# Turning attention outputs by 36-column products, and a shorter lead for the maxima at level 0

### Which function is being tuned?

```python
scores = jnp.einsum('bhqd,bhkd->bhqk', q, k) / hd ** 0.5
attn = jax.nn.softmax(scores, axis=-1)
o = jnp.einsum('bhqk,bhkd->bhqd', attn, v).transpose(0, 2, 1, 3).reshape(B, S, D)
```

### What was edited?

`turn_out` no longer transposes 128x128 four times. It multiplies the same outputs, as weights, with 36 columns of the identity: those numbered 32m to 32m+8. The four results stand side by side in 144 columns of the bank, and the copy that follows reads them contiguously, where it picked 9 of every 32 before. This holds in all three attention loops. Besides, the attention of level 0 calls the loop with a lead of 2 groups in place of 3.

```diff
@@ attention_loop
     oT = c.ps[:, 7, :]
+    USED = 4 * (HD + 1)
+    used_columns = c.ident[:, :].rearrange("p (m n) -> p m n", n=32)[:, :, 0:HD + 1]
@@ turn_out
                 for g in range(G):
-                    last = nc.tensor.transpose(c.ps[:, ring.bank(i, n), g * P:(g + 1) * P], at.oTs[:, g * P:(g + 1) * P], c.ident[:, :])
+                    last = nc.tensor.matmul(c.ps[:, ring.bank(i, n), g * USED:(g + 1) * USED], at.oTs[:, g * P:(g + 1) * P], used_columns,
+                                            start=True, stop=True)
                 last.then_inc(s2_ready, 1)
@@ empty
                 if name == "out":
                     act.wait_ge(heads_ready, i)
-                    nc.scalar.activation(at.out[:, :, :], bank.rearrange("p (h n) -> p h n", n=32)[:, :, 0:HD + 1], ACT.Copy).then_inc(s2_read, 1)
+                    nc.scalar.activation(at.out[:, :, :].rearrange("p h n -> p (h n)"), bank[:, 0:G * USED], ACT.Copy).then_inc(s2_read, 1)
@@ l0_attention
-        attention_loop(c, at, 3, keys_placed=keys_placed)
+        attention_loop(c, at, 2, keys_placed=keys_placed)
```

### What did one profiled run look like?

The page is one execution under the profiler, slowest core; times in us unless marked ns, Lnnn a source line. Parts: engine busy times, 40 slices in busy tenths (PEclk is TensorE's granted clock), DMA queues, the critical chain, the costliest instruction groups (busy, mean ns, idle before and its releaser), DMA issues. The chain is left out here.

```text
span 3793.2 us, 127348 instructions
## 1 busy us (share of the span) xinstructions
PE 3169.5 (84%) x54136; PEld 2068.2 (55%) x54136; DVE 2935.6 (77%) x3631; ACT 2527.9 (67%) x4874; POOL 594.6 (16%) x1629
## 2 busy tenths in 40 slices
PE   2999999659998798555587589999999999999538
PEld 1666666425555576122345356666666666666424
DVE  5999999538885212799547499999999999999553
ACT  1899999527778343433123179999999999999522
POOL 0000001023211000266000011111111111111210
PEclk7999999859999899799788689999999999999759
DMA  4000000130000000342018755555555555555310
GB/s 121 9 8 9 8 10 6 42 78 12 12 7 3 18 17 15 131 148 78 6 45 233 193 123 123 134 119 130 125 128 128 120 133 120 135 121 131 92 30 11
DMA packets 190763, 295.10 MB, mean 78 GB/s; under 512 B 87922, under 2 KB 119994, under 8 KB 189142
## 3 DMA queue, kind: packets, MB, share of 16 engines
q1 hardware_dynamic: 185238, 275.64, 28.5%
q10 hardware_dynamic: 2608, 6.37, 0.8%
q0 software_dynamic: 2352, 4.99, 0.5%
HBM read 224.83 MB, written 53.35 MB: 73 GB/s over the span
## 5 line engine op out<-in xcount | busy, mean ns | idle before, releaser
L889 ACT ACTIVATE channels_qk<-psum 128x512 f32<-128x512 f32 x3842 | 2060.3, 595 | 257.4 <-PE psum L718 221.3
L957 DVE TENSOR_REDUCE l2f_chunk_max<-psum 128x2 f32<-128x1024 f32 x1144 | 1323.5, 1217 | 79.3 <-PE psum L694 72.8
L957 DVE TENSOR_REDUCE chunk_max<-psum 128x2 f32<-128x1024 f32 (+2 forms) x832 | 916.3, 1156 | 100.4 <-PE psum L694 55.3
L694 PE MATMUL psum<-l2f_k_parts,l2f_q_parts 48*128 48x512 bf16 x2288 | 696.8, 388 | 42.0 <-DVE l2f_chunk_max L957 31.0
L718 PE MATMUL psum<-l2f_q_parts,l2f_k_parts 51*128 51x128 bf16 x8968 | 706.1, 217 | 3.6 <-issue 3.6
L736 PE MATMUL psum<-channels_qk,l2f_v_and_ones 128*9 128x128 f32 x17920 | 698.4, 274 | 12.1 <-issue 11.1
L694 PE MATMUL psum<-k_parts,q_parts 48*128 48x512 bf16 (+3 forms) x1664 | 427.6, 384 | 101.8 <-DMA q_parts<-q_rows_dram 70.6
L718 PEld LDWEIGHTS psum<-l2f_q_parts,l2f_k_parts 51*128 51x128 bf16 x8968 | 482.1, 94 | 34.8 <-ACT channels_qk L889 25.9
L736 PE MATMUL psum<-channels_qk,v_and_ones 128*9 128x128 f32 x12544 | 494.2, 276 | 0.9 <-ACT channels_qk L889 0.5
L718 PE MATMUL psum<-q_parts,k_parts 51*128 51x128 bf16 x6272 | 433.3, 219 | 32.8 <-DMA q_parts<-minus_max_rows 12.1
L736 PEld LDWEIGHTS psum<-channels_qk,l2f_v_and_ones 128*9 128x9 f32 x17920 | 386.2, 90 | 119.3 <-issue 24.1
(11 more groups left out here) (488 smaller groups left out, 3126.1 us busy)
## 6 DMA issues: line engine op xcount, KB each, us to landing
l2f_k_parts<-l2f_k_parts_dram SPq DMA_DIRECT2D x588, 192.0 KB, 3.7
l2f_v_and_ones<-expert_v_dram SPq DMA_DIRECT2D x144, 288.0 KB
l1a_bc_rows<-ssm_rows_dram SPq DMA_DIRECT2D x32, 512.0 KB, 4.6
expert_v_dram<-l2f_v_and_ones SPq DMA_DIRECT2D x8, 1152.0 KB, 9.4
channels_qk<-ssm_rows_dram SPq DMA_DIRECT2D x16, 512.0 KB
l2f_q_parts<-l2f_gathered_q_parts SPq DMA_DIRECT2D x444, 16.0 KB
k_parts<-k_rows_dram ACTq DMA_DIRECT2D x32, 192.0 KB, 7.0
q_parts<-q_rows_dram SPq DMA_DIRECT2D x64, 96.0 KB, 2.5
```

The lines of the kernel that those rows point to most:

```text
L694: last = nc.tensor.matmul(c.ps[:, 2 * (n % 2) + j, 0:width], at.q[64 * j:64 * j + ROWS, tile % SLOTS, pair, :], kx(tile)[64 * j:64 * j + R ...
L889: nc.scalar.activation(at.prob[:, s % 4, j, 0:kts, :].rearrange("p k q -> p (k q)"), c.ps[:, ring.bank(i, n), 0:kts * 2 * P], ACT.Exp, sca ...
L957: v.tensor_reduce(at.mx[:, 4 * g + 2 * pp:4 * g + 2 * pp + 2, chunk], c.ps[:, 2 * (n % 2):2 * (n % 2) + 2, 0:span.width(tile, chunk)], X, ...
```

### What were the times without the change?

| | before |
|---|---|
| median of three runs | 3803.92 us (3802.51 to 3805.05) |
| the profiled execution, its own time | 3794.94 us |
| its span in the profile | 3793.2 us |
| TensorE (PE) busy | 3169.5 us, 84% |
| VectorE (DVE) busy | 2935.6 us, 77% |
| ScalarE (ACT) busy | 2527.9 us, 67% |
| GpSimd (POOL) busy | 594.6 us, 16% |
| mean granted clock of TensorE | 0.922 |
| attention of level 0, 150 to 300 us: PE, DVE, ACT busy | 147.50, 147.18, 140.74 of 150 us |
| routed attention, 2400 to 3400 us: PE, DVE, ACT busy | 985.37, 956.51, 927.20 of 1000 us |

### What happened to the run time?

The kernel now needs 0.62% more time.

The changed kernel is slower. Its median is 3829.31 us (3826.41 to 3836.65, five runs) against 3803.92 us (3801.53 to 3813.96, five runs) of before: ratio 1.0062, 95% interval 1.0044 to 1.0080, about 25 us.

What follows compares the result with a forecast made beforehand. Score reduction on VectorE and matmuls on TensorE, nearly balanced, were taken to bound the attention loops, with each tile's turn on the path. Gains of 8 us (turn) and 6.5 us (lead) made 14.5 us: 3789.5 us, range 3780 to 3799.

Steps and rivals of the forecast that it cites:

- What sets the pace: Attention loops: VectorE's score reduction and TensorE's matmuls nearly balance; turning outputs, 0.59 us once a tile, idles VectorE 0.70 us.
- The price of a product: Output turn: 0.11 to 0.12 us per f32 product, about 0.45 us for four, gaining 0.14 us a tile.
- How often: Tiles whose turn gains: 16 at level 0, 35 routed and half of 16 causal, 59 in all.
- the first term: Output turn in all three attention loops: 59 tiles gain 0.14 us each, 8 us in total.
- The lead: Level 0 prologue: one group of maxima less saves 9.2 us; 1 and 1.5 to 2 come back, net 6.5.
- The strongest way to slower: Level 0: maxima 0.5 us late in 63 later groups lose 31 us, ending about 3815 us; given little chance.

### Why was the prediction wrong?

The prediction was 3789.5 us, 14.5 us faster than before, in a range from 3780 to 3799 us; measured were 3829.31 us against 3803.92, 25.4 us slower. The main cause is the turning of the outputs by f32 products, 1.01 us per tile in place of the 0.59 us of transposes.

**What sets the pace: right.** The prediction said that score reduction and matmuls are nearly in balance in the attention loops, and that the turning of the outputs idles VectorE once a tile. It does, and at level 0 so strictly that every 0.1 us of a turn is 0.1 us of waiting: the turn took 0.20 us with bf16 products, 0.59 with transposes and 1.01 with f32 products, and VectorE waited 0.32, 0.70 and 1.12 us behind it. Whole tiles took 37.32, 37.70 and 38.13 us, and in the routed loop 38.42, 38.81 and 39.23 us. In the causal loop a longer turn cost as much, but the shorter one of bf16 gave back only 0.22 of 0.39 us.

**The price of a product: the step that failed, and the main cause.** The prediction took 0.11 to 0.12 us for a f32 product with 128x128 weights, so 0.45 us for four, a gain of 0.14 us per turn. It got this from 3.8 us of TensorE for "thirty-two products". They are sixteen: the projection that follows the loop issues one product for each of 16 token tiles, and the profile counts 32, because an f32 product is two pairs of load and matmul. Per product it is 0.24 us, and four make 0.95 us. Measured: 8 loads and 8 matmuls per turn, 0.97 us of loads, a turn of 1.01 us in place of 0.59. Over 67 turns that is 28 us, and with this turn alone, the lead as before, the kernel took 3831.54 us, 27 us more than before. A transpose is a single pair, with a load of 140 ns where a product's is 192. So the change swapped four pairs with cheap loads for eight with dearer ones, and saved only streaming, which the loads mostly cover: with all 128 columns a turn took 1.09 us, 0.08 more than with 36.

The Trainium skill bears on both halves. "TensorE: Matmul & The Clock Gate", section "Terms", says that TensorE's load and matmul have a transpose mode that is 4 times as fast for FP32. The trace agrees in direction, not in size, for this shape: 0.59 us for four transposes against 1.09 us for four products of the same 128 columns, 1.8 times. "FP8 and Floating Point Precision", section "TensorE Precision Notes", has true FP32 taking four passes through the array. The profile lists two pairs of load and matmul per product; whether a pair holds two passes it does not show.

A row that would have told it stood among those read before the prediction: the products of probabilities and values of one step, which are 2 x 2 x 2 = 8 in the code and f32, appear as x16 in the timeline.

**How often: undersized.** The prediction counted the causal turns half, 59 in place of 67. They count in full: with the f32 products and the lead as before, five causal tiles at a clock of 1.00 took 125.88 us in place of 123.77, 0.42 us more each. The whole causal loop grew by 8.2 us, 1.5 more than 16 such turns; its start ran longer at the low clock, with 0.82 granted from 50 to 100 us into the loop against 0.89 before. With the right price and this count the first term is 28 us of loss, in place of 8 us of gain.

**The lead: right in direction and nearly in size.** Predicted were 6.5 us of net gain: 9.2 less in the prologue, 1 back for a group that now has maxima, 1.5 to 2 back for the exposed transfer of the first maxima. With the shorter lead and the transposes kept, level 0's loop became 5.95 us shorter in the trace. The first tile was done 7.1 us earlier and the last two gave 1.2 us back. The prediction had 8.3 us for a group without maxima, which no row shows; in the kernel before, 36 exponentials at the end of the loop took 17.78 us, so the 16 of a group take 7.9, and against 9.3 with maxima that is 1.4 back. VectorE's wait after the prologue rose from 0.26 to 2.94 us, 2.7 us where 1.5 to 2 were allowed, and the transfer is only a part of it: in the changed kernel it landed at 95.67 us, 0.35 us after the prologue's last maximum, and the first scores with the maximum taken off started at 96.73 us. The rest of the wait was not taken apart. The whole kernel's median fell by 5.2 us, with an interval (0.9972 to 1.0007) that does not exclude zero. The danger that the prediction named, maxima late in every group, did not come: no wait for their transfer shows between 160 and 660 us.

**The sum.** 28 us of loss and 6 us of gain make 22 us; the three loops show 25.1 us (+1.0, +8.3, +15.8) and the medians 25.4. Of the 3 us between, 1.6 stand in the causal loop, beyond its 16 turns, and go with its longer start at the low clock; 1.1 stand in the routed loop and are not explained. The strongest way to slower that the prediction named, late maxima at up to 31 us, was thus the wrong one: the loss lay in the term that it took for sure.

### What carries over to other kernels?

Before pricing a matmul from a profile's group, divide the group's count by the products that the code issues: an f32 product shows as two pairs of load and matmul, a transpose or a bf16 product as one. Where the data turned is the loaded operand and f32, trimming the streamed columns saved almost nothing here, 0.08 of 1.09 us. What made the difference was whether it was loaded for a transpose, for an f32 product or for a bf16 one. And where a side job stands between two engines in balance, as in the loops of level 0 and the routed attention here, its length on TensorE can go one for one into the other's wait, so even 0.4 us of it, 67 times, decides the sign of a change.

### What did the runs show that was not expected?

The stretch between the first two attention loops, which no kernel here changes, took 69.5 us before, 71.6 with only the lead shortened and 70.6 with f32 products of 128 columns, but 75.1 us in the changed kernel, 75.1 with its 36-column products and the old lead, and 75.7 with the same products in bf16. The granted clock goes with it. Windows behind the loop, before and then after (PE, PEld, DVE, ACT, POOL busy; PEclk; DMA):

```profile
708.00:712.00 4.00, 3.15 (x27) 2.92 (x28) 2.24 (x2) 2.06 (x4) 0.00 (x0) 1.00 0.00 0
712.00:716.00 4.00, 2.52 (x23) 2.33 (x21) 3.35 (x5) 0.00 (x0) 0.00 (x0) 1.00 0.00 0
```

```profile
708.00:712.00 4.00, 2.38 (x12) 2.27 (x12) 2.40 (x2) 1.06 (x3) 0.41 (x1) 0.50 0.02 4
712.00:716.00 4.00, 3.31 (x16) 2.91 (x15) 0.14 (x1) 1.62 (x3) 0.00 (x0) 0.50 0.00 0
```

In the first the granted clock stays at 1.00 (2.4 GHz) while the outputs are projected, in the second it is at 0.50 (1.2 GHz), and a load of the projection takes a median of 333 ns in place of 192. Ahead of it TensorE had been busy for 7.48 of the 8 us from 696 to 704 us and 1.58 of the next 4 before, and for 8.00 and 2.67 in the changed kernel. The drop also came with the 36-column f32 products at the old lead and with those in bf16, one slower and one faster than before, and not with 128-column products, so it does not follow the total. All three kernels with 36 columns have it and the three others do not; with one trace of each, chance is not excluded, and what decides it was not tested. It is 5.6 of the 13.2 us by which the two profiled executions differ outside the loops, and a caution against reading a difference of two single traces as the change's own.

The clock also differs at the start of the causal loop, and there inside the code that was changed: from 50 to 100 us into the loop 0.89 was granted before, 0.79 in the changed kernel, and 1.00 with products of 128 columns, whose causal loop grew least of the three kernels with f32 products (4.7 us against 8.3 and 8.2).
